# Attention values as two fp16 products over stacked high and low parts, with the probabilities turned by a DMA

## The diff under test

For batches 2 to 7 the values' product is done in fp16. Before it, once: VectorE takes the largest magnitude of the values of batches 2 to 7, TensorE turns and spreads it, and a power of two scale `v_scale` comes of it. Then, for each batch: ScalarE and VectorE split the values into a high and a low fp16 part, and four DMAs stack them over the batch's own `valo` as high, low, high (231 rows, in 128 and 103). ScalarE writes the scaled probabilities' high part twice, VectorE the low part, GpSimd zeroes the padding to 256 columns, and one transposing DMA turns all four tiles (128 x 1024 fp16). A tile's product is then two fp16 matmuls of 512 columns, with 128 and 103 rows, accumulated in one bank. The turns of the probabilities on TensorE and ScalarE's copy of them are left out for these batches. The products and VectorE's additions stand one place later (a3, a4, a1, a2 in place of a2, a3, a4, a1). The reciprocal sums are multiplied with the inverse scale. A few load semaphores are joined.

```diff
+        STACKED = 2
+        PAIR = 2 * P
+        p_parts = xn1[:, 0, :].bitcast(F16)
+        p_T = xn1[:, 1, :].bitcast(F16).rearrange("p (k n) -> p k n", k=2 * TILES)
+        v_parts = probT[:, :].bitcast(F16)
+        v_hi, v_lo = v_parts[:, 0:D], v_parts[:, D:2 * D]
+        LEFT = P - KEYS
...
@@ sync_program
+            def p_turn(b):
+                w.wait_ge(p_lo, b - STACKED + 1)
+                w.wait_ge(p_pad, b - STACKED + 1)
+                e.dma_start_transpose(p_T, p_parts).then_inc(p_turned, 16)
+
+            def stack_values(b):
+                up, under = v_stack(b)
+                w.wait_ge(v_lo_made, b - STACKED + 1)
+                e.dma_start(up[0:KEYS, :], v_hi).then_inc(v_stacked, 16)
+                e.dma_start(up[KEYS:P, :], v_lo[0:LEFT, :]).then_inc(v_stacked, 16)
+                e.dma_start(under[0:KEYS - LEFT, :], v_lo[LEFT:KEYS, :]).then_inc(v_stacked, 16)
+                e.dma_start(under[KEYS - LEFT:2 * KEYS - LEFT, :], v_hi).then_inc(v_stacked, 16)
...
             for t in range(4, NT):
                 store(t - 3)
+                attention_part(t)          # s == 2: stack_values(b), p_turn(b)
                 h_turn(t - 1)
                 if t + 1 < NT:
                     x_turn(t + 1)
@@ gpsimd_program
+            def pad_probs(b):              # at the end of tile s == 1
+                w.wait_ge(xn_turned, TILES * (b + 1))
+                e.memset(p_parts.rearrange("p (i n) -> p i n", i=TILES)[:, :, 3 * KEYS:PAIR], 0.0).then_inc(p_pad, 1)
@@ scalar_program
+            def prob_high(b):              # after exps(b), s == 1
+                w.wait_ge(exp_done, TILES * (b + 1))
+                w.wait_ge(xn_turned, TILES * (b + 1))
+                twice = prob[:, :, :].rearrange("p i (a n) -> p i a n", a=1).broadcast_to([P, TILES, 2, KEYS])
+                e.mul(by_part(0, 2).rearrange("p i (a n) -> p i a n", a=2), twice, UPLIFT).then_inc(p_hi, 1)
+
+            def value_high(b):             # s == 1, "d apply"
...
+                e.activation(v_hi, valo[0:KEYS, b, :], ACT.Copy, scale=v_scale[0:KEYS, :]).then_inc(v_hi_made, 1)
@@ vector_program
+            def prob_low(b):               # s == 2, "d stats"
+                w.wait_ge(p_hi, b - STACKED + 1)
+                e.scalar_tensor_tensor(by_part(2, 3), prob[:, :, :], UPLIFT, by_part(0, 1), ALU.mult, ALU.subtract).then_inc(p_lo, 1)
+
+            def value_tops():              # once, tile 4, "a4"
+                w.wait_ge(loads["valo_rest"], 16 * rest_moves())
+                e.tensor_reduce(top_v[0:KEYS, :], valo[0:KEYS, STACKED:NBATCH, :].rearrange("p b n -> p (b n)"), axis=AX_X,
+                                op=ALU.max, apply_absolute_value=True).then_inc(v_top, 1)
...
+            def value_low(b):              # s == 1, "a3"
+                w.wait_ge(v_hi_made, b - STACKED + 1)
+                e.scalar_tensor_tensor(v_lo, valo[0:KEYS, b, :], v_scale[0:KEYS, :], v_hi, ALU.mult, ALU.subtract).then_inc(v_lo_made, 1)
@@ tensor_program
             def att_values(b, i):
                 at = value_bank(b, i)
                 take(at, (x1_made, b * TILES + i + 1))
+                if b >= STACKED:
+                    up, under = v_stack(b)
+                    w.wait_ge(p_turned, 16 * (b - STACKED + 1))
+                    w.wait_ge(v_stacked, VALUES_MOVED * (b - STACKED + 1))
+                    e.matmul(bank[at][:, 0:D], p_T[:, 2 * i, :], up, start=True, stop=False)
+                    e.matmul(bank[at][:, 0:D], p_T[0:3 * KEYS - P, 2 * i + 1, :], under[0:3 * KEYS - P, :], start=False, stop=True).then_inc(att_mm, 1)
+                    return
                 w.wait_ge(prob_sb, b + 1)
...
                 elif (s, at) == (1, "a1"):
+                    if b == STACKED:
+                        top_turn("v_top", top_v[0:KEYS, :], v_top, v_top_turned, v_pow)
                     att_scores(b, 1)
                     att_turn(b, 2)
                 elif (s, at) == (1, "a2"):
+                    if b == STACKED:
+                        power_spread("v_pow", pow_v, v_pow, v_pow_mm, v_ready)
```

More of the change, by code:

```diff
@@ L32 @@
 DOWN = 1.0 - 2.0 ** -22
+UPLIFT = 2.0 ** 10
 H_SHRINK = 2.0 ** -5
@@ L99, in build @@
         neg_half = sb("neg_half", [P, TILES])
-        scal = sb("scal", [P, 16])
+        scal = sb("scal", [P, 20])
         tanh_a, tanh_f = scal[:, 0:1], scal[:, 1:2]
@@ L105, in build @@
         pow_gu, pow_d = (scal[0:1, i:i + 1] for i in (13, 14))
+        top_v, p_v, inv_v, v_fold = (scal[:, i:i + 1] for i in (15, 16, 17, 18))
+        pow_v, v_scale = scal[0:1, 19:20], sb("v_scale", [P, 1])
         fold_gu, fold_d = sb("fold_gu", [P, 1]), sb("fold_d", [P, 1])
@@ L156, in build, with v_stack, by_part @@
         probT = sb("probT", [KEYS, TILES * P])
+        STACKED = 2
[5 more added lines that the diff above has]
+        LEFT = P - KEYS
+        assert KEYS <= P and 3 * KEYS <= PAIR and TILES * P == D
+        def v_stack(b):
+            both = valo[:, b, :].bitcast(F16)
+            return both[:, 0:D], both[:, D:2 * D]
+        def by_part(i, j):
+            return p_parts.rearrange("p (i n) -> p i n", i=TILES)[:, :, i * KEYS:j * KEYS]
         xwork = sb("xwork", [P, 3 * D])
@@ L255, in build @@
             elif t > 3:
-                turns += xn[2:4] if s == 1 else []
+                turns += ([("v_top", 0), xn[2], ("v_pow", 0), xn[3]] if b == STACKED else xn[2:4]) if s == 1 else []
                 turns += xn[0:2] if s == 0 else []
@@ L278, in value_bank, with rest_moves @@
             return (5, 4)[i % 2] if b == 0 else (5, 7, 4, 5)[i] if b == 1 else 5
+        def rest_moves():
+            return sum(len(list(value_moves(b))) for b in range(STACKED, NBATCH))
         loads = {}
@@ L289, in build @@
         consts = sem("consts")
-        pool_step, dve_step, act_step = sem("pool_step"), sem("dve_step"), sem("act_step")
+        pool_step, dve_step = sem("pool_step"), sem("dve_step")
         qk_mm, bias_turned, bqk_mm, bqk_turned, ctx_turned, key_mm = (sem(n) for n in ("qk_mm", "bias_turned", "bqk_mm", "bqk_turned", "ctx_turned", "key_mm"))
@@ L297, in build @@
         gate_mm, up_mm, down_mm = (sem(n) for n in ("gate_mm", "up_mm", "down_mm"))
-        x_turned, h_turned = sem("x_turned"), sem("h_turned")
+        x_turned, h_turned, p_turned = sem("x_turned"), sem("h_turned"), sem("p_turned")
         qk_sb, bias_sb, bqk_row_sb, bqk_sb, ctx_sb, key_sb, wo_sb, vo_sb = (
@@ L334, in value_moves @@
                 row += k
-        for n in range(1, NBATCH):
+        for n in range(1, STACKED):
             load_sem(f"valo{n}")
+        load_sem("valo_rest")
+        v_stacked = sem("v_stacked")
+        VALUES_MOVED = 4 * 16
+        p_hi, p_lo, p_pad, v_hi_made, v_lo_made = (sem(n) for n in ("p_hi", "p_lo", "p_pad", "v_hi_made", "v_lo_made"))
+        v_top_turned, v_pow_mm, v_top, v_pow, v_ready = (sem(n) for n in ("v_top_turned", "v_pow_mm", "v_top", "v_pow", "v_ready"))
         for r in range(KD):
             load_sem(f"wkq{r}"), load_sem(f"wd{r}")
-        for name in ("biases", "ctx", "bo", "ga", "gf", "wo", "wv"):
+        for name in ("biases", "ctx", "bo", "gates", "wo", "wv"):
             load_sem(name)
@@ L382, in move_values @@
                         w.wait_ge(gu_q, NPAIR)
-                    e.dma_start(valo[d0:d0 + k, n, :], valo_raw[o:o + k, q, :]).then_inc(loads[f"valo{n}"], 16)
+                    e.dma_start(valo[d0:d0 + k, n, :], valo_raw[o:o + k, q, :]).then_inc(loads[f"valo{n}" if n < STACKED else "valo_rest"], 16)
             for r in range(KD):
@@ L395, in sync_program @@
             load_x(0)
-            e.dma_start(tanh_a, g_xattn.rearrange("(a d) -> a d", a=1).broadcast_to([P, 1])).then_inc(loads["ga"], 16)
-            e.dma_start(tanh_f, g_ffn.rearrange("(a d) -> a d", a=1).broadcast_to([P, 1])).then_inc(loads["gf"], 16)
+            e.dma_start(tanh_a, g_xattn.rearrange("(a d) -> a d", a=1).broadcast_to([P, 1])).then_inc(loads["gates"], 16)
+            e.dma_start(tanh_f, g_ffn.rearrange("(a d) -> a d", a=1).broadcast_to([P, 1])).then_inc(loads["gates"], 16)
             for j in range(6, NPAIR):
@@ L424, in h_turn, with attention_part @@
                 e.dma_start_transpose(h_T[t % 2], h_parts[:, :]).then_inc(h_turned, 16)
+            def p_turn(b):
[9 more added lines that the diff above has]
+                e.dma_start(under[KEYS - LEFT:2 * KEYS - LEFT, :], v_hi).then_inc(v_stacked, 16)
+            def attention_part(t):
+                b, s = t // TILES + 1, t % TILES
+                if STACKED <= b < NBATCH:
+                    if s == 2:
+                        stack_values(b)
+                        p_turn(b)
             def store(t):
@@ L593, in pool_program @@
                 h_divide(t, 1)
+                if t % TILES == 1 and STACKED <= t // TILES + 1 < NBATCH:
+                    pad_probs(t // TILES + 1)
                 h_times(t, 0)
@@ L600, in scalar_program @@
             w = Waits(e)
```

(99 more changed lines are left out.)

## What the kernel has to compute

```python
# cross attention, residual with a tanh gate
kp = ctx @ Wk.T;  vp = ctx @ Wv.T + bv;  qp = layernorm(x) @ Wq.T + bq
probs = softmax(qp @ kp.T / sqrt(512))          # 512 x 77 per batch
x = x + tanh(g_xattn) * ((probs @ vp) @ Wo.T + bo)
# feed-forward, each operand quantized to FP4 in blocks of 16 with an fp32 scale
xn = layernorm(x)
gate, up = q(xn) @ q(w_gate).T, q(xn) @ q(w_up).T
x = x + tanh(g_ffn) * (q(silu(gate) * up) @ q(w_down).T)
```

## Baseline

| | before |
|---|---|
| time, median of 3 runs | 886.4 us (886.09 to 886.81) |
| the profiled execution's own time | 887.63 us |
| its span in the trace | 885.8 us |
| TensorE matmul busy | 866.8 us, 98% |
| VectorE busy | 663.4 us, 75% |
| ScalarE busy | 371.9 us, 42% |
| GpSimd busy | 363.0 us, 41% |
| DMA, share of 16 engines' span | 30.7% |
| granted TensorE clock | 1.0 |
| attention values, matmul instructions x64 | 0.59 us each in the trace |

### Its profile

How to read it: one execution, slowest core, us unless ns; L and a number is a source line. 1 busy time by engine, 2 the same in 40 slices (tenths; PEclk the granted TensorE clock), 3 DMA queues, 4 the chain that set the end, 5 groups by cost and what they waited for, 6 DMA issues and landing times. The chain is left out here.

```text
span 885.8 us, 11620 instructions
## 1 busy us (share of the span) xinstructions
PE 866.8 (98%) x4273; PEld 449.4 (51%) x4273; DVE 663.4 (75%) x1030; ACT 371.9 (42%) x655; POOL 363.0 (41%) x358
## 2 busy tenths in 40 slices
PE   9899998999999999999999999999999999999997
PEld 5565545544554455444644455445544554444443
DVE  6899989689767776778677867786767867777753
ACT  3565575733542344434353344334433444233320
POOL 4596566244433343235323443344333523333321
PEclk9999999999999999999999999999999999999999
DMA  9622020243233332432142224322222222133322
GB/s 320 247 93 86 17 58 13 47 122 74 57 87 75 57 58 45 104 55 59 41 87 46 57 57 104 57 57 56 57 46 57 57 57 54 39 64 64 64 46 69
DMA packets 141362, 64.47 MB, mean 73 GB/s; under 512 B 126447, under 2 KB 126455, under 8 KB 141305
## 3 DMA queue, kind: packets, MB, share of 16 engines
q1 hardware_dynamic: 141305, 63.73, 30.7%
HBM read 22.76 MB, written 8.39 MB: 35 GB/s over the span
## 5 line engine op out<-in xcount | busy, mean ns | idle before, releaser
L1332 PE MATMUL banks<-wgu_hi,x_T 128*128 128x512 f16 (+1 forms) x1536 | 441.4, 361 | 2.2 <-DVE arena L1086 1.1
L1332 PE MATMUL banks<-wgu_lo,x_T 128*128 128x512 f16 (+1 forms) x768 | 277.5, 361 | 0.0
L1432 PE MATMUL banks<-wd,arena 128*128 128x512 f16 x1056 | 234.8, 379 | 1.5 <-DMA arena<-h_parts 1.5
L1332 PEld LDWEIGHTS banks<-wgu_hi,x_T 128*128 128x128 f16 x1536 | 150.2, 98 | 157.5 <-issue 3.8
L1432 PEld LDWEIGHTS banks<-wd,arena 128*128 128x128 f16 x1056 | 103.3, 98 | 125.2 <-issue 6.9
L467 POOL TENSOR_TENSOR arena<-arena,h_r 128x1024 f32<-128x1024 f32 (+1 forms) x60 | 98.2, 1637 | 127.8 <-DVE h_r L927 127.8
L467 POOL TENSOR_TENSOR arena<-arena,h_s 128x1024 f32<-128x1024 f32 x64 | 88.8, 1389 | 141.6 <-issue 101.8
L709 ACT ACTIVATE arena<-banks,scal 128x512 f32<-128x512 f32 (+1 forms) x96 | 62.3, 649 | 184.3 <-PE banks L1332 184.3
L1332 PEld LDWEIGHTS banks<-wgu_lo,x_T 128*128 128x128 f16 x768 | 75.2, 98 | 79.3 <-issue 5.3
L467 POOL TENSOR_TENSOR xwork<-xwork,x_s 128x512 f32<-128x512 f32 x32 | 34.1, 1065 | 172.9 <-DVE xwork L975 172.9
L1086 DVE SCALAR_TENSOR_TENSOR arena<-arena,scal,banks 128x512 f32<-128x512 f32 (+1 forms) x90 | 61.1, 679 | 49.6 <-PE banks L1332 40.9
(11 more groups left out here) (142 smaller groups left out, 940.2 us busy)
## 6 DMA issues: line engine op xcount, KB each, us to landing
ring<-in_x_dram SPq DMA_DIRECT2D x8, 1024.0 KB, 5.4
out_dram<-ring SPq DMA_DIRECT2D x32, 256.0 KB, 2.0
arena<-in_L_ffn_w_down_dram SPq DMA_DIRECT2D x4, 704.0 KB, 4.0
arena<-in_L_ffn_w_gate_dram SPq DMA_DIRECT2D x5, 512.0 KB, 10.2
arena<-in_L_ffn_w_up_dram SPq DMA_DIRECT2D x5, 512.0 KB, 10.4
ring<-in_L_xattn_Wk_dram SPq DMA_DIRECT2D x4, 256.0 KB, 5.9
ring<-in_L_xattn_Wq_dram SPq DMA_DIRECT2D x4, 256.0 KB, 6.3
wd<-in_ctx_dram SPq DMA_DIRECT2D x1, 1024.0 KB
```

Of the source, the lines that this page charges most:

```text
L1332: ended = e.matmul(at, l, r, start=(i == 0), stop=(i == len(terms) - 1))
L1432: ended = e.matmul(down_ps(t)[:, :], l, r, start=(k == 0 and i == 0), stop=(k == KH - 1 and i == 2))
```

## Forecast, written ahead of the run

The prediction took TensorE, busy for 98% of the span, to bound the kernel. From 886.4 us it took 15 us of removals and added 2.5 us, giving 873.9, so 874 us, range 870.5 to 880.

## Timing with the edit

The edit saved 1.6% of the run time.

| | before | after |
|---|---|---|
| time, median | 886.61 us (886.09 to 888.01, 4 runs) | 872.12 us (871.96 to 872.22, 4 runs) |
| ratio | | 0.9837, 95% interval 0.9825 to 0.9849 |
| span of the profiled execution | 885.8 us | 870.1 us |
| first matmul of tile 4 to first matmul of tile 31 | 634.3 us | 620.3 us |

What follows compares the result with a forecast made beforehand.

Steps and rivals of the forecast that it cites:

- The kernel is bound by TensorE: Whole kernel: TensorE is busy for 98% of the span, so time taken out of its stream comes off one for one.
- The wait of 1.5 us behind a transposing DMA: TensorE in the steady part: its only wait there, 1.5 us behind one transposing DMA.
- The other engines hid their work: DVE, ScalarE, GpSimd: a few operations of 0.3 to 0.8 us a batch and one maximum of about 3 us, mostly hidden.
- 24 products: Values products on TensorE, six batches: two fp16 matmuls replace one fp32 product, 0.45 us saved each, 10.8 us.
- The gap ahead of the first product of a batch: TensorE behind the copy of the turned probabilities: a 0.26 us gap goes in six batches, 1.6 us.
- The turns of the probabilities: TensorE, six batches: four fp32 turns removed per batch save 0.44 us a batch, 2.6 us.
- The scale of the values on TensorE: TensorE: one small turn and one spread for the values' scale, with their waits, add about 1 us once.
- The queue: Four of six batches: probabilities' transpose, issued behind a 1024 KB load, lands near 367; 1 to 2 us allowed in all.
- The removals: TensorE, six batches: fp32 turns, the products' fp32 form and the gap ahead of them go, together 15 us.
- the additions: Scale work on TensorE, small delays from other engines and the queue: 2.5 us added in the sum.
- The way to a slower kernel that the prediction named: Probabilities' transpose lands some 4 us late every batch or holds up x and h transposes; TensorE stands, 890 us; slower 0.06.

## Looking back

### Why the prediction was right

The prediction was 874 us with a range of 870.5 to 880; 872.1 was measured, 14.5 us less than before. The main cause of the gain is that TensorE, busy for 98% of the span before and after and hardly ever short of work in the steady part, has less to do: the fp16 form of the values' product. With only these 24 products put back to fp32 products of the same size (of other operands, so that the attention's values were left out of the output), the changed kernel gave back 10.2 us of the 14.0 in the trace (630.5 against 620.3 us from the first matmul of tile 4 to that of tile 31; 634.3 before).

- **The kernel is bound by TensorE, so what leaves its stream leaves the end.** It held. The tiles that the change doesn't touch kept their lengths to 0.01 us, and each of the three removals below (the products' form, the gap, the turns), tried by a kernel of its own, moved the stretch from tile 4 to tile 31 by what the starts of the matmuls gave it. The wait of 1.5 us behind a transposing DMA, which the prediction placed in the steady part, stands in both traces 11 us before the end (at 875.1 and 859.5 us), so it played no part. The other engines hid their work, though one piece was underpriced: VectorE's share of splitting the values took 1.67 us a batch, where the prediction gave 0.3 to 0.8 us to each such operation. In all VectorE was 14 us busier.
- **24 products, 0.45 us each, 10.8 us.** They were worth 0.43 us each, 10.3 us: 0.86 us in fp32 against 0.43 in fp16. That the forecast came so close isn't its working: its own figures, 0.97 us for a product against 0.44, give 0.53 us each and 12.7 in all, and it took 0.45 without saying why. The 0.97 is the length of a batch's first product, the only one of the four that takes so long. The 0.86 us is four times the 0.216 us that one 512-column fp16 matmul takes in this stream, and two fp16 products of stacked parts take two of them. The Trainium skill says the same (FP8 and Floating Point Precision, TensorE Precision Notes): true fp32 is four passes through the array. With that rule the trace agrees, 0.86 us against 0.216.
- **The gap ahead of the first product of a batch, 0.26 us, 1.6 us in all.** It was mis-sized: the first product also took 0.11 us longer than the others (0.97 against 0.86), and both went, 0.37 us a batch, 2.2 us in all. It is no effect of fp16: with the fp32 products only moved one place later in the old kernel, the stretch from tile 4 fell by 2.2 us. The gap is a wait for ScalarE's copy of the turned probabilities, which ends at 359.93 us in the trace before, 0.05 us ahead of the product:

```profile
359.37 0.56 ACT L700 COPY probT<-banks 77x512 f32<-77x512 f32 x1
359.98 0.30 PEld L1408 LDWEIGHTS banks<-valo,probT 77*128 77x128 f32 x2 [0.59 <-ACT probT L700]
```

One place later TensorE comes to the product some 9 us after such a copy. Why the first product took 0.11 us longer is open.
- **The turns of the probabilities, 2.6 us.** Right: put back alone into the changed kernel, they cost 2.6 us.
- **The scale of the values on TensorE, 1 us once.** Right: tile 5, which holds its turn and its spread, grew from 24.81 to 25.79 us. 0.30 us of it is a new wait for a copy of ScalarE, which comes 1.5 us later in the tile than before:

```profile
240.18 1.12 PE L1453 MATMUL banks<-keyq,xnT 128*128 128x77 f32 x8 [0.30 <-ACT xnT L747]
```

- **The queue, 1 to 2 us, since the probabilities' transpose would land near 367 us, about when TensorE comes to the first product.** This is the step that failed; it cost nothing. The 367 is on the clock of the kernel before, where the third tile of batch 3 starts at 354.1 us: 12.9 us into the tile. In the changed kernel the tile starts at 351.0, the transpose lands 11.1 us into it and TensorE comes to the product at 14.3. SyncE and the product in the trace after, and the landing of the transposes:

```profile
354.07 0.40 SPq L391 DMA_DIRECT2D ring<-in_x_dram  x1
354.51 0.84 SPq L464 DMA_DIRECT2D valo<-probT  x1
...
356.99 0.77 SPq L467 DMA_DIRECT2D valo<-probT  x1
357.87 1.27 SPq L459 DMA_TRANSPOSE xn<-xn  x1
364.04 4.12 SPq L454 DMA_TRANSPOSE arena<-h_parts  x1
365.29 0.38 PE L1527 MATMUL banks<-valo,xn 128*128 128x512 f16 x1
```

```profile
DMA to landing us min/median/max: 3.1/4.1/4.6
```

The estimate had put the transpose's 3.2 us behind the whole of the load's 5.4. But issuing the four moves keeps SyncE for 3.4 us, the load is in flight meanwhile, and the transpose, issued 3.8 us behind the load, lands 4.3 us later, at 362.2. TensorE takes it up at 365.29, so there were 3.1 us to spare, and 2.4 in the tightest batch (265.89 + 4.6 = 270.5, taken up at 272.88). In the two batches without a load of x the landing took 3.1 and 3.2 us, in the four with one 4.1 to 4.6, so the load costs the transpose 0.9 to 1.5 us, not its own 5.4. The third tiles have the same length with and without a load.

The removals came to 15.1 us against 15.0, the additions to 1.0 against 2.5: 14.1, where the trace from tile 4 on shows 14.04. That the removals meet to 0.1 us is partly luck, as the low gap and the high price of a product made up for each other. The way to a slower kernel that the prediction named, TensorE standing for a transpose that lands some 4 us late in every batch, can be brought about. With the transpose issued only behind the h transpose of the tile (the larger one, which turns the hidden activations), 9 to 12 us later than in the changed kernel, the kernel took 919.6 us. The 890 us named were too low even for 4 us: 4 us in six batches on top of 874 are 898. Here TensorE stood 5.6 us in each of six batches, 33.7 us, and lost another 12.4 us in the stretches at half clock that followed, which the prediction didn't have.

The profiled spans differ by 15.7 us, 1.7 more than that, and 1.6 of it lie ahead of tile 4. It starts at 209.1 us in the changed kernel and 210.6 in the old one, but also at 209.5 in the old kernel with the products moved, and at 209.4, 210.6 and 211.4 in three variants of the changed one. So the start-up scatters by up to 2.3 us between executions with the same start-up code. The four runs of the changed kernel agree within 0.3 us, where other kernels here spread over 2 to 4 us, so a part of the 14.5 us in the medians may be this scatter; the 14.0 us from tile 4 on are free of it. What in the start-up scatters is open.

### What to carry to other kernels

Where one engine is busy for 98% and its neighbours' starts are evenly spaced, count in distances between starts, not in busy times: here four terms read that way (0.37 and 0.44 us a batch, 0.43 us a product, 0.98 us once) added up to 14.2 us where the trace shows 14.0. An fp32 product that feeds such a stream can pay as two fp16 products over stacked parts, when its splitting fits into the other engines' slack. For an operand that comes by DMA, work out the landing from its issue time plus the landing time of a like transfer with others in flight, and keep some us of margin: with a stop of 5.6 us the loss was 7.05 to 8.5 us, more than the wait.

### What was unexpected of the hardware

- With the probabilities' transpose issued late, TensorE stood 5.6 us in a batch and its granted clock was then 0.50, for the next 4.7 us in the first of these stops: 512-column matmuls came 0.38 to 0.43 us apart instead of 0.216. A stop cost 8.4, 7.5 or 7.05 us in all (third tiles of 30.66, 29.76 and 29.31 us against 22.26), and the three batches after these repeat the three sizes within 0.1 us. The clock fell within the stop, and where it fell earlier less was left to pay: the window of the first stop shows 0.90, that of the second 0.73. The Trainium skill has this rule (TensorE: Matmul & The Clock Gate, Part 1: The HAM clock gate): the clock has two levels, 1.2 and 2.4 GHz, and inactivity brings the lower one. The row with 0.50 agrees; windows with values between can be read as stretches that hold some of both. So read, the 4.7 us at 0.50 and the 4.5 us at 0.89 behind the first stop hold 5.7 us at half clock, and the matmuls there lost 2.8 us, half of 5.6.
- A 1 MB load in flight lengthened the landing of a 128x1024 fp16 transpose from 3.1 or 3.2 us to no more than 4.6, with both issued from one queue and moves of 231 KB issued between them; the 3.1 and 3.2 have the moves alone ahead of them.
